# Forty products of a constant block between the expert tiles and the second layer

## What was changed

Between the loop over the expert tiles and the second layer, TensorE multiplies a constant 128 x 128 block of ones (bfloat16) by the same block read four times over (128 x 512), 40 times, into bank 5 of PSUM. Nothing reads the results, and the products wait for no semaphore and raise none.

```diff
+GAP_PRODUCTS = 40
 ...
+            def keep_clocked(n):
+
+                for _ in range(n):
+                    T.matmul(ps[:, 5, :], onesb[:, :], onesb[:, :].unsqueeze(1).broadcast_to([P, 4, P]), start=True, stop=True)
+
             def sums(i):
 ...
+            keep_clocked(GAP_PRODUCTS)
             pe.wait_ge(y_copied, STEPS)
             for j in range(NT + 4):
                 for step, lag in ((down2, 4), (sums, 0), (turn2, 3), (turn1, 1), (hadamard2, 2), (condition1, 0), (up, 1), (hadamard1, 0)):
```

## The computation

```python
def _L0_ffn_ref(x, gate_w, w11, w33, w22, sw1, sw2, sw3):
    xf = x.reshape(-1, DIM)                      # 1024 x 256
    w, idx = _gate(xf, gate_w)                   # 6 of 32 experts for each token
    c = jnp.zeros((T, E), xf.dtype).at[jnp.arange(T)[:, None], idx].add(w)
    g = jnp.einsum('td,eid->tei', xf, w11)
    u = jnp.einsum('td,eid->tei', xf, w33)
    act = jax.nn.silu(g) * u
    y = jnp.einsum('tei,te,edi->td', act, c, w22)
    shared = jax.nn.silu(xf @ sw1.T) * (xf @ sw3.T) @ sw2.T
    return (y + shared).reshape(x.shape)

def hbitlinear(x, w, bits):                      # in the second layer
    xh = fwht(x)                                 # Walsh-Hadamard transform
    xq = act_quant(xh, bits)                     # round by the row's largest value
    wq = weight_quant(w)                         # -1, 0, 1 times a scale
    return jnp.einsum('bsh,oh->bso', xq, wq)

def _L1_ffn_ref(hidden_states, w_up, w_down):
    h = hbitlinear(hidden_states, w_up, 8)
    h = jnp.square(jax.nn.relu(h))
    return hbitlinear(h, w_down, 8)

x = x + _L0_ffn_ref(_L0_cond_ref(x, itok_B_0_7, L0_cond_weights, fside_8xS_0), ...)
x = x + _L1_ffn_ref(_L1_cond_ref(x, itok_B_0_7, L1_cond_weights), ...)
```

## Where the time went without the edit

| | before |
|---|---|
| median of 3 executions | 246.45 us (246.32 to 246.55) |
| the profiled execution | 245.57 us, its span 243.8 us |
| TensorE products (PE) | 209.0 us busy, 86% of the span |
| TensorE weight loads (PEld) | 183.2 us, 75% |
| VectorE (DVE) | 149.7 us, 61% |
| ScalarE (ACT) | 118.5 us, 49% |
| GpSimd (POOL) | 94.8 us, 39% |
| mean granted TensorE clock | 0.947 of full speed |

### Profiler output for the unedited kernel

One profiled execution on the slowest core, in us unless ns is written; L12 is line 12 of the kernel. 1 busy time (PEld: TensorE's weight loads), 2 busy tenths in 40 slices (PEclk: granted clock), 3 DMA queues, 4 the chain that ended last, 5 costly groups with the idle time before them and its releaser, 6 DMA issues.

```text
span 243.8 us, 4552 instructions
## 1 busy us (share of the span) xinstructions
PE 209.0 (86%) x1441; PEld 183.2 (75%) x1441; DVE 149.7 (61%) x477; ACT 118.5 (49%) x231; POOL 94.8 (39%) x108
## 2 busy tenths in 40 slices
PE   0479798987999999999999999999418989999853
PEld 0249587766999999899999999999204777888641
DVE  0974979652599944435445466675880377777761
ACT  2053114244566666666675455774000466677641
POOL 3000000067775767654201141477777777200000
PEclk9999899999999999999999999999955899999975
DMA  5989999724566999998943853566733333200101
GB/s 184 401 347 277 410 395 400 263 75 121 164 196 193 267 336 305 305 266 277 297 144 100 291 171 111 153 178 210 225 102 108 108 100 102 81 26 23 42 22 43
DMA packets 24775, 47.66 MB, mean 196 GB/s; under 512 B 4272, under 2 KB 16432, under 8 KB 24368
## 3 DMA queue, kind: packets, MB, share of 16 engines
q1 hardware_dynamic: 19104, 33.87, 40.0%
q0 software_dynamic: 4608, 13.38, 19.4%
q10 hardware_dynamic: 1040, 0.13, 0.3%
HBM read 34.78 MB, written 17.83 MB: 216 GB/s over the span
## 4 chain that ended last, share of the span: by engine, by line
PE 71%; DVE 16%; ACT 3%; issue 3%; DMA 3%; POOL 2%; ACTq 1%; SPq 1%; DVEq 0%; POOLq 0%
PE ps L473 29%; PE ps L482 14%; PE ps L463 4%; PE ps L535 4%; PE ps L561 4%; PE ps L520 3%; PE ps L528 2%; DVE cond_sel L741 2%; DMA cond_w<-in_cond 2%; PE ps L377 1%; PE ps L552 1%; PE ps L369 1%; POOL xgT_area L310 1%; PE ps L567 1%; DMA xg_area<-y_rows,fetch 1%
## 5 line engine op out<-in xcount | busy, mean ns | idle before, releaser
L473 PE MATMUL ps<-xgT_area,wt_area 128*128 x632 | 77.3, 275 | 1.3 <-ACT xgT_area L634 1.3
L473 PEld LDWEIGHTS ps<-xgT_area,wt_area 128*128 128x128 f32 x632 | 75.0, 192 | 2.6 <-issue 1.8
L295 POOL DMA_INDIRECT xg_area<-xf_rows,slot_token x48 | 45.9, 956 | 66.5 <-DMA xf_rows<-scores 44.4
L622 ACT COPY wt_area<-W 128x512 f32 x79 | 44.9, 618 | 3.9 <-issue 3.9
L482 PE MATMUL ps<-W,h 128*128 x158 | 40.7, 380 | 0.0
L936 DVE TENSOR_TENSOR h<-sg,ps 128x256 f32<-128x256 f32 (+1 forms) x40 | 16.7, 416 | 36.3 <-ACT sg L639 36.1
L310 POOL DMA_INDIRECT xgT_area<-y_rows,fetch x24 | 23.5, 977 | 37.2 <-SPq L254 20.8
L945 DVE TENSOR_SCALAR y_area<-ps,w_col 128x256 f32<-128x256 f32 x79 | 34.7, 479 | 4.4 <-PE ps L482 0.4
L482 PEld LDWEIGHTS ps<-W,h 128*128 128x128 f32 x158 | 27.0, 191 | 2.3 <-issue 0.3
L634 ACT COPY xgT_area<-ps 128x512 f32<-128x512 f32 x24 | 14.1, 586 | 24.1 <-PE ps L463 24.1
L639 ACT ACTIVATE sg<-ps 128x256 f32<-128x256 f32 (+1 forms) x40 | 15.2, 381 | 21.5 <-PE ps L473 21.5
(11 more groups left out here) (157 smaller groups left out, 288.4 us busy)
## 6 DMA issues: line engine op xcount, KB each, us to landing
W<-in_experts SPq DMA_DIRECT2D x8, 1536.0 KB, 15.0
y_rows<-y_area SPq DMA_DIRECT2D x39, 256.0 KB, 2.7
y_rows<-in_experts SPq DMA_DIRECT2D x16, 320.0 KB
X<-in_x SPq DMA_DIRECT2D x1, 1024.0 KB, 6.2
xf_rows<-xgT_area SPq DMA_DIRECT2D x1, 1024.0 KB, 5.5
out<-X SPq DMA_DIRECT2D x8, 128.0 KB, 1.7
W<-in_experts SPq DMA_DIRECT2D x1, 768.0 KB, 7.3
xg_area<-xf_rows,slot_token POOLq DMA_INDIRECT x48, 3.9
```

Source lines behind the costliest of these rows:

```text
L295: nc.gpsimd.indirect_dma_start(xg[:, s % XR, t, :], None, xf_dram, bass.IndirectOffsetOnAxis(slot_token[:, 2 * s + t:2 * s + t + 1], 0)).t ...
L473: mm = T.matmul(halfbank(2 + s % 2)[:, t, c * P:(c + 1) * P], w_now[:, s % 2, t, at:at + INTER], xgT[:, bass.ds(xs[t], 1), k, :], start=(k ...
L622: ins = A.copy(w_now[:, s % 2, t, :], W[:, bass.ds(es[t], 1), 0:KD * 2 * INTER].rearrange("p a c -> p (a c)"))
```

## Timing with the edit

The kernel needs nearly the same time, 0.47% less.

The changed kernel takes 245.43 us (median of 16 executions, 243.33 to 246.63) against 246.49 us before (16 executions, 245.17 to 247.63). The ratio is 0.9953, with a 95% interval of 0.993 to 0.9976: faster by 0.47%, about 1.1 us, where 2.55 us were forecast.

What follows compares the result with a forecast made beforehand. The kernel waits for fetched rows with TensorE idle, then runs the second layer's first serial steps at half clock. Holding the clock saves 2.4 us there; 246.45 - 2.5 gives about 243.9 us, between 242.9 and 245.5.

Steps and rivals of the forecast that it cites:

- The length of the forty products: In the idle gap before the second layer: 0.225 us each, forty 9.0 us, ending near 182.1, before the landing at 184.10.
- The feared case: In the gap: a product with weight load takes about 0.45 us, holding up first sums some 4 us, 250 us; slower 0.06.
- The price of half clock in the first blocks: Second layer's first blocks: at full clock, some 5.4 us of TensorE chain time shrinks to 3.0 us, 2.4 us less.
- The gain reaches the end: Behind the first blocks: block 1's fetch takes back a few tenths at most, later fetches have slack, turns are TensorE-bound.
- If the clock stays up: From 184.10 to 190.6: the condition, full clock after the forty products, on which the 2.4 us saving was reckoned.
- the thin use of TensorE from 182 to 187: Behind the forty products: the clock may still fall there, which would leave 0.5 to 1.5 us of the gain.

## Looking back

### Why the prediction was right in the price of the clock and wrong in that the clock holds

**The main cause.** The forecast was 2.55 us of gain; 1.06 us were measured. The 245.43 us lie just inside the stated range of 242.9 to 245.5, but the gain is 0.42 of the forecast one. The gain was reckoned as if the clock stayed up to the end of the second block. It does so only in some executions. The forty products end about 2.4 us before the rows of block 0 have landed (182.2 and 184.56 in the changed kernel's trace), and then TensorE works in short pieces between waits. In three of five traces the clock fell to half (1.2 GHz) in that stretch, near 185.9 twice and near 189.1 once, before or as the long Hadamard products of block 0 began. The stretch from the landing to the end of block 1's Hadamard products then took 10.5, 10.5 and 9.4 us, against 9.8 to 10.2 in the four traces without the forty products; in the two traces in which the clock held it took 7.76 us. The mean over the five is 0.86 us below the mean of before. With ten more products of the same kind in the waits of blocks 0 and 1 the clock held in both traces, and the stretch took 7.84 and 7.83 us. Of eleven executions of that kernel ten had a mean clock of 0.986 to 0.991 and one 0.970; with the forty products alone five of 22 timed executions had 0.982 or more, and the others 0.965 to 0.974. What gain was measured may come mostly from the last turns, which the forecast left out (below).

**The length of the forty products: right.** The prediction took 0.225 us for one, 9.0 us for all, from eight products with 128 columns in 0.45 us. They took 8.80 us and delayed nothing. The page "TensorE: Matmul & The Clock Gate" of the Trainium skill, section "Wait — 56ns, not 53.3ns?", has 215.7 ns from start to start for 512 columns at full clock, by which forty would be an estimated 8.6 us; the trace agrees within 0.2 us. The feared case, products of twice that length that hold up the first sums, did not occur.

**The price of half clock in the first blocks: right.** The prediction scaled 5.4 us of TensorE's time on the chain by 1.15 to 2.07 and got 2.4 us. Where the clock held, the stretch was shorter than the mean of 10.04 us of the four traces without the forty products by 2.3 us with the forty products alone (7.76 us) and by 2.2 us with ten more.

**The gain reaches the end: right.** From the end of block 1's Hadamard products to block 7's second ones all eleven traces show 40.17 to 40.24 us. No fetch and no other engine takes the gain back there.

**"If the clock stays up": the step that failed.** The prediction named the thin use of TensorE from 182 to 187 as a risk that would leave 0.5 to 1.5 us, and still put its number on the case in which nothing falls. The likelier case was the fall. A sign of it stood in the trace of before. In the last turns there the clock fell near 234.9, with no idle time before it of more than 1.58 us (windows: bounds, length, PE, PEld, DVE, ACT, POOL busy, PEclk, DMA share, GB/s):

```profile
232.00:233.00 1.00, 0.00 (x0) 0.00 (x0) 0.69 (x6) 0.97 (x3) 0.00 (x0) 1.00 0.00 0
233.00:234.00 1.00, 0.43 (x4) 0.42 (x4) 0.97 (x3) 0.52 (x1) 0.00 (x0) 1.00 0.00 0
234.00:235.00 1.00, 0.73 (x7) 0.51 (x5) 0.83 (x3) 0.69 (x1) 0.00 (x0) 0.95 0.00 0
235.00:236.00 1.00, 1.00 (x6) 0.94 (x6) 0.00 (x0) 0.00 (x0) 0.00 (x0) 0.50 0.29 99
```

The 16 timed executions agree with the traces: the mean clock was 0.982 and 0.987 in two, which took 243.33 and 243.86 us, near the forecast 243.9, and 0.965 to 0.974 in the other fourteen, whose median is 245.48 us. Every trace with a clock of 0.974 or less had lost it in the first two blocks.

**Why it differs between executions.** In the same code the clock fell about 1.4 us after the landing, 2.5 us after it, or not at all. The waits don't tell the cases apart: the three behind the forty products were 0.57 to 0.72 us in the traces with a fall and 0.59 to 0.72 us in those without. The same page of the Trainium skill, section "What's actually happening", says that the chip's watch on TensorE's activity is free-running: "it doesn't reset when your kernel starts". The traces agree with that, in that nothing in the program differs between the executions, but they don't show the watching itself. The cause stays open.

**What the sum left out: the last turns.** The prediction took them as unchanged. In the three traces of the kernel before the clock fell there, and the last turns took 6.6 to 7.4 us; in the four traces of the changed kernel it fell once (6.96 us) and held three times (5.71 us). The means differ by 1.0 us. With products put into the waits of the last turns alone, without the forty, they took 5.71 us, and the kernel took 0.9885 of the time of before (0.9831 to 0.9939). So the measured gain may owe more to this term than to the one that was forecast, by an estimate from the traces: where the clock fell in the first two blocks, the changed kernel's stretch there took 10.1 us in the mean, no less than the 10.0 us of before, yet the fourteen executions with the lower clock are 1.0 us faster than before. The 1.0 us of the last turns would make that up. That the change came out faster in most executions would then be luck as far as the forecast goes. No timed comparison separates the two terms, and why the clock falls less often in the last turns, which the change does not touch, is open. It held there in both traces with ten more products in blocks 0 and 1, too.

### What to carry to other kernels

Products that bridge an idle gap of TensorE should reach to the point where dense work begins, as the ten more did here, and not only to the end of the idle time: look at the granted clock in windows of 1 us behind the gap, and fill the short waits there too. Put a chance on the clock's fall in each thin stretch and weight the gain by it, instead of forecasting the held case. Where a clock falls by chance, one trace of either kernel misleads: divide several traces into the same stretches and compare those.

### What the runs showed of the hardware

Behind the forty products, in the first trace of the changed kernel, the clock fell though TensorE had not stood idle for more than 0.72 us at a time, with 0.66, 0.43 and 0.41 us of work in the three windows of 1 us to 186; waits of 0.59 to 0.72 us at the same places left it up in two other executions. The landing of block 0's rows, behind code that is the same in all these kernels, came between 183.4 and 188.1 us after the span's start, a spread of 4.7 us, which is more than any gain studied here.
